# Small-head attention: values of two heads share one 32-row cell of the sums

**Trace summary.** How to read it: one execution, slowest core, us unless ns; L and a number is a source line. 1 busy time by engine, 2 the same in 40 slices (tenths; PEclk the granted TensorE clock), 3 DMA queues, 4 the chain that set the end, 5 groups by cost and what they waited for, 6 DMA issues and landing times. The chain is left out here.

```text
span 7144.7 us, 188221 instructions
## 1 busy us (share of the span) xinstructions
PE 5952.3 (83%) x79612; PEld 4324.0 (61%) x79612; DVE 4756.6 (67%) x16855; ACT 2861.5 (40%) x4942; POOL 1026.5 (14%) x922
## 2 busy tenths in 40 slices
PE   4454559898898788888889889999999999999997
PEld 3343446666666477777767656666666666666665
DVE  6777975545547866666644477677686776776864
ACT  2221224444442521111111155566556555565563
POOL 1213531212110100000000011201110111011101
PEclk7666779999988955555599999999999999999998
DMA  1000000000000000000000000000000000000000
GB/s 35 1 0 3 1 31 1 1 1 1 1 1 5 5 3 3 3 3 3 3 24 1 10 11 2 7 6 2 11 2 2 11 2 7 6 2 7 2 2 15
DMA packets 59221, 43.50 MB, mean 6 GB/s; under 512 B 21577, under 2 KB 54157, under 8 KB 58259
## 3 DMA queue, kind: packets, MB, share of 16 engines
q1 hardware_dynamic: 49849, 26.26, 1.4%
q10 hardware_dynamic: 8538, 5.27, 0.3%
HBM read 29.42 MB, written 2.10 MB: 4 GB/s over the span
## 5 line engine op out<-in xcount | busy, mean ns | idle before, releaser
L276 DVE TENSOR_REDUCE peak<-ps 128x8 f32<-128x1024 f32 (+1 forms) x832 | 817.0, 1024 | 235.5 <-PE ps L191 234.8
L320 ACT ACTIVATE e<-ps,H_lowT_s 128x1024 f32<-128x1024 f32 x384 | 406.7, 1110 | 212.4 <-PE ps L215 212.4
L320 ACT ACTIVATE e<-ps,H_lowT_c 77x1024 f32<-77x1024 f32 x384 | 405.1, 1104 | 202.0 <-PE ps L215 202.0
L229 PEld LDWEIGHTS ps<-e,H_vt 128*32 128x32 f32 (+1 forms) x12288 | 313.3, 110 | 245.1 <-ACT e L320 130.7
L2485 POOL TENSOR_TENSOR H_rstd<-H_veps,neghalf 128x4 f32<-128x4 f32 (+1 forms) x148 | 161.9, 1094 | 1965.5 <-DVE H_veps L2481 1965.5
L229 PE MATMUL ps<-e,H_vt 128*32 128x128 f32 (+1 forms) x12288 | 423.5, 277 | 18.0 <-DVE xs L296 13.1
L215 PE MATMUL ps<-H_qr,H_km 32*128 32x128 f32 (+1 forms) x12288 | 418.9, 271 | 0.0
L215 PEld LDWEIGHTS ps<-H_qr,H_km 32*128 32x128 f32 (+1 forms) x12288 | 396.8, 166 | 13.7 <-issue 0.3
L191 PE MATMUL ps<-H_km,H_qr 32*128 32x512 f32 (+1 forms) x3072 | 392.2, 532 | 0.0
L2176 ACT ACTIVATE F_rz<-F_gsum 128x32 f32<-128x32 f32 x256 | 58.6, 229 | 822.6 <-DVE F_gsum L2121 822.6
L328 ACT ACTIVATE oT<-ps 128x512 f32<-128x512 f32 x416 | 248.4, 597 | 299.4 <-PE ps L229 293.1
(11 more groups left out here) (633 smaller groups left out, 13850.9 us busy)
## 6 DMA issues: line engine op xcount, KB each, us to landing
H_f<-in_L_xcond_f_w SPq DMA_DIRECT2D x12, 256.0 KB
H_nw<-in_L_xcond_n_w SPq DMA_DIRECT2D x18, 128.0 KB, 2.2
A_cond<-in_cond ACTq DMA_DIRECT2D x1, 2048.0 KB, 11.6
G_w<-in_L_ffn_w SPq DMA_DIRECT2D x8, 256.0 KB
G_w<-in_L_ffn_w ACTq DMA_DIRECT2D x8, 256.0 KB, 8.0
out_x<-x_all SPq DMA_DIRECT2D x1, 2048.0 KB, 8.7
ctx_rows<-in_ctx SPq DMA_DIRECT2D x1, 1232.0 KB
D_wq<-in_L_xcond_attn_wq SPq DMA_DIRECT2D x2, 512.0 KB
```

Of the source, the lines that this page charges most:

```text
L229: last = nc.tensor.matmul(ps[PAD_COLS * s:PAD_COLS * (s + 1), FLAT, r * S:(r + 1) * S], vt_of(u)[0:keys, QUAD * r + s, :], e[0:keys, half, ...
L276: last = nc.vector.tensor_reduce(peak[:, HL * half:HL * (half + 1)], view, AX.X, ALU.max, negate=True)
L320: nc.scalar.activation(e[0:keys, half, :], ps[0:keys, AGAIN[half]:AGAIN[half] + 2, :].rearrange("p b t -> p (b t)"), ACT.Exp, bias=low(u) ...
```

**Starting point.**

| | before |
|---|---|
| time, median of 3 | 7143.05 us |
| profiled execution, its own time | 7146.52 us |
| its span | 7144.7 us |
| TensorE matmul busy, mean granted clock | 5952.3 us (83%), 0.855 |
| VectorE busy | 4756.6 us (67%) |
| ScalarE busy | 2861.5 us (40%) |
| GpSimd busy | 1026.5 us (14%) |
| us 2300 to 2452 (attention of section E): TensorE busy, granted clock | 133.30 of 152 us, 0.99 |
| us 4200 to 4300 (first attention of section H): TensorE, VectorE, ScalarE busy, granted clock | 94.87, 82.79, 65.45 of 100 us, 1.00 |

**Reference program.**

```python
NL, D, H, DFF = (6, 128, 16, 512)
HD = D // H                                   # 8

def _attn(q, k, v, mask):
    scores = jnp.einsum('bqhd,bkhd->bhqk', q, k) / np.float32(np.sqrt(HD))
    scores = jnp.where(mask[:, None, None, :], jnp.float32(-jnp.inf), scores)
    w = jax.nn.softmax(scores, axis=-1)
    return jnp.einsum('bhqk,bkhd->bqhd', w, v)
```

**Modification.** Two heads to a cell.

The weights of two heads now go to the two halves of the same 32 columns (16 each: 8 features, ones, zeros, and zeros where the other head sits), and their products are summed in the same 32 partitions. The number of matmuls in `values`, their weight columns and moving columns stay; their order changes, and the second of each pair accumulates. The sums take 256 columns instead of 512, so `flatten` copies half as much and `flip` turns two blocks instead of four. GpSimd lays the values out with two copies of half the size instead of one, and sets the ones in four memsets instead of one, once per section.

```diff
-                for c in range(2):
-                    r = 2 * half + c
-                    for s in range(QUAD):
-                        last = nc.tensor.matmul(ps[PAD_COLS * s:PAD_COLS * (s + 1), FLAT, r * S:(r + 1) * S], vt_of(u)[0:keys, QUAD * r + s, :],
-                                                e[0:keys, half, (QUAD * c + s) * S:(QUAD * c + s + 1) * S], start=True, stop=True,
-                                                skip_group_check=True)
+                for x in range(2):
+                    for c in range(QUAD):
+                        i = 2 * c + x
+                        last = nc.tensor.matmul(ps[PAD_COLS * c:PAD_COLS * (c + 1), FLAT, half * S:(half + 1) * S], vt_of(u)[0:keys, HL * half + i, :],
+                                                e[0:keys, half, i * S:(i + 1) * S], start=(x == 0), stop=(x == 1), skip_group_check=True)
                 last.then_inc(sem["pv_done"], 1)
 
             def flip(u):
                 pe.wait_ge(sem["o_read"], first + u + 1)
-                for r in range(QUAD):
-                    last = nc.tensor.transpose(ps[:, FLAT, r * S:(r + 1) * S], oT[:, r * S:(r + 1) * S], ident[:, :])
+                for half in range(2):
+                    last = nc.tensor.transpose(ps[:, FLAT, half * S:(half + 1) * S], oT[:, half * S:(half + 1) * S], ident[:, :])
                 last.then_inc(sem["o_flipped"], 1)
...
-                p = ps[:, FLAT, :].rearrange("p (h d) -> p h d", d=PAD_COLS)
+                p = ps[:, FLAT, 0:2 * S].rearrange("p (h d) -> p h d", d=PAD_COLS // 2)
...
-                nc.scalar.activation(oT[:], ps[:, FLAT, :], ACT.Copy).then_inc(sem["o_read"], 1)
+                nc.scalar.activation(oT[:, 0:2 * S], ps[:, FLAT, 0:2 * S], ACT.Copy).then_inc(sem["o_read"], 1)
...
+        def in_cell(t, x):
+
+            return t.rearrange("p u (m x) (c y) -> p u m x c y", x=2, c=2)[:, :, :, x, x, :]
...
-                            nc.gpsimd.tensor_copy(vt[0:n, g % 2, :, :, 0:HD],
-                                                  values_all[0:n, group(g), :].rearrange("p u (h d) -> p u h d", d=HD)).then_inc(sem["spread"], 1)
+                            for x in range(2):
+                                last = nc.gpsimd.tensor_copy(in_cell(vt[0:n, g % 2], x)[:, :, :, 0:HD],
+                                                             values_all[0:n, group(g), :].rearrange("p u (m x d) -> p u m x d", x=2, d=HD)[:, :, :, x, :])
+                            last.then_inc(sem["spread"], 1)
```

More of the change, by code:

```diff
@@ L1587, in _ @@
                         step(nc.gpsimd.memset(vt[:], 0.0))
-                        nc.gpsimd.memset(vt[:, :, :, :, HD:HP], 1.0)
+                        for b in range(2):
+                            for x in range(2):
+                                nc.gpsimd.memset(in_cell(vt[:, b], x)[:, :, :, HD:HP], 1.0)
                         pool.wait_ge(sem["var_ready"], 1)
@@ L1811, in _ @@
                                 pool.wait_ge(sem["pv_done"], 2 * U * (g - 1))
-                            nc.gpsimd.tensor_copy(vt[:, g % 2, :, :, 0:HD],
-                                                  vr[:, g * U:(g + 1) * U, :].rearrange("p u (h d) -> p u h d", d=HD)).then_inc(sem["spread"], 1)
+                            for x in range(2):
+                                last = nc.gpsimd.tensor_copy(in_cell(vt[:, g % 2], x)[:, :, :, 0:HD],
+                                                             vr[:, g * U:(g + 1) * U, :].rearrange("p u (m x d) -> p u m x d", x=2, d=HD)[:, :, :, x, :])
+                            last.then_inc(sem["spread"], 1)
                 rest()
```

**Effect.** The kernel needs nearly the same time, 0.48% more.

The change made the kernel slower: 7177.64 us, the median of 7 runs (7165.12 to 7190.58), beside 7143.45 us (7141.23 to 7148.32, 7 runs) for the kernel before on the same chip. The ratio is 1.0048 (95% interval 1.0037 to 1.0058). The runs also lie wider apart: 25 us, where those of before span 7 us. The mean granted clock goes with the time: 0.852 in the run of 7165.12 us, 0.847 in those of 7190.19 and 7190.58 us. The profiled execution took 7170.38 us (span 7168.5), one of the faster ones, 23.8 us over the span of before.

What follows compares the result with a forecast made beforehand. The prediction took each unit to be bound by the chain from `again` through ScalarE's exponential to TensorE's scores, values and output piece. Only the attentions' ends gained: 7143 - 3 = 7140 us, range 7129 to 7149 us.

Steps and rivals of the forecast that it cites:

- a fall of the clock by the added idle time: Whole kernel: called less likely than the wait in paired matmuls, as TensorE in section E, busy 133 of 152 us, kept 0.99.
- the steady part: Repeating chain of a unit: two transposes fewer only lengthen TensorE's wait for the exponential, so no time is saved.
- the added wait: TensorE's idle before the mask matmuls (L175): about 0.33 us more a unit, from 0.25 to about 0.58 us.
- pairs are free: Matmuls of `values`: accumulating need not cost; L215 accumulates at 270 ns a record, L229 without it takes 276 ns.
- The strongest way to a slower end: Pairs in `values`: second matmul waits for first, 0.05 us per half, 42 us over 416 units; slower by over 0.2%: 0.08.
- 2 to 3 us at the ends of attentions: Values waiting for the division, 14.6 us in 20 waits: at most 6 us comes back, 2 to 3 us counted.

**Why the prediction was wrong.**

The prediction was 7140 us, no change that can be measured, in a range of 7129 to 7149 us; the change measured 7177.64 us beside 7143.45.

**The main cause.** The change halves the transposes that turn the sums back, and with them takes TensorE work out of the first units of the cross attentions (the six of the 13 attentions that read the context; a unit is one of an attention's 32 batches). The granted clock falls to its lower level (0.50) at the start of some of them with either kernel. Before, it was at full speed again after about one unit; after, it stayed down for about five. In the profiled execution three of the six cross attentions took 10 to 12 us more than the other three for it, and all six together 24.9 us more than before, as much as the whole span grew (23.8 us). With two transposes put back in each unit, their products thrown away, the kernel took 7138.34 us, ratio 0.9992 (0.9982 to 1.0001) to the kernel before, beside which each of these ran. With them put back in the first five units of each cross attention alone it took 7152.06 us, ratio 1.0008 (0.9998 to 1.0018), and with three bf16 matmuls in their place 7150.58 us, ratio 1.0007 (0.9997 to 1.0016). Taking two transposes out of each unit of the kernel before, with nothing else of the change, made it 7201.57 us, ratio 1.0088 (1.0067 to 1.0110). Which property of the work counts stays open: at half clock TensorE was busy nearly all the time with either kernel.

The Trainium skill, "TensorE: Matmul & The Clock Gate", Part 1, has the same two levels and says that activity releases the throttle. The runs agree in part: 7138.34 us with the two transposes put back beside 7177.64 without them, but in the kernel after TensorE was busy for 25.55 of 26 us by the profile and the clock stayed at 0.50. The Trainium skill also says there that the number of matmuls at the lower level at a kernel's start (cold ones) varies from run to run. The 25 us between the runs after, at mean granted clocks from 0.852 to 0.847, would fit; but one execution of each kernel has a trace, and no run shows how that number varies.

**The step that failed** is the sentence that a fall of the clock by the added idle time is less likely, since in section E TensorE was busy 133 of 152 us and kept 0.99. That stretch was at full speed, and a clock that holds says nothing of whether one that has fallen comes back. The rows to look for were those of a recovery: the trace of before shows 0.50 from 4865 to 4871 us, at the start of a cross attention, and two of the six with a second unit of over 8 us. The prediction used neither, and set no price on a fall. Nor does added idle time explain the loss: the clock falls with either kernel, and TensorE hardly idled while it was down. The kernel before gave a sign as well: it runs 48 filler matmuls at the start of the other attentions, by a helper named `keep_clock`, and none at the cross attentions.

**Right in the outcome: the steady part.** The forecast was that the transposes lie in the shadow of the exponential, so that dropping two only lengthens a wait. The wait of the mask matmuls for the exponential grew from 117.4 to 162.8 us, and the last 22 steps of a cross attention, from unit to unit, take 105.89 us before and after. Its size was off: the added wait was forecast at 0.33 us a unit, half of the 0.66 us of four transposes. Two transposes take 0.44 us in the trace after, so 0.22 us were saved. In the unit from which the forecast was read, in an attention on the tokens, this wait stayed at 0.26 us (0.25 before), and TensorE idles ahead of the turned peaks there. In a cross attention it grew from 0.36 to 0.58 us.

**Right: pairs are free.** The matmuls with the values, where the second of a pair now accumulates, take 276 ns a record in both kernels over the same stretch at full speed. The strongest way to a slower end was put on these pairs, on a wait of the second matmul for the first, at 7185 us, near what was measured, but that was chance: with the pairs kept and the transposes put back the loss is gone, and without any pair and with two transposes less it is there.

**Not borne out: 2 to 3 us at the ends of attentions.** The wait of the values for the division (14.6 us before) left the list of the longest, but that for the exponential at the same line grew from 4.5 to 24.9 us. A gain at the ends cannot be read from the time: even with the transposes put back, the interval of the ratio, 0.9982 to 1.0001, includes 1.

**What to carry to other kernels.**

Work of TensorE that stands in the shadow of another engine has no price in the chain of waits, but it may be what brings the clock back after a fall, so look at windows of granted clock at the start of each stage before removing it. Look for the places where the clock falls and count how long it takes to come back; a steady stretch at full speed is no witness for a short one after a gap. If such work must go, filler in those few units alone (60 transposes here, 7152.06 us instead of 7177.64) gives back most of the loss.

**What the runs showed that was not expected.**

- A TensorE that the profile calls busy for 25.55 of 26 us was kept at half clock, in the kernel after; in the kernel before with two turns it was 41.09 of 42 us. Two transposes more a unit, 0.22 us at full clock, were enough to lift it within about a unit.
- With work taken off TensorE the runs spread: 25 us between the fastest and the slowest of 7 after, 46 us of 4 runs of the kernel before with two transposes instead of four. The kernel before itself spread over 7 us in 7 runs and 16 us in 19.
- The clock also fell just behind the last unit of three of the six cross attentions after, and of none before. What that costs was not isolated.
